# Opening order of a two-layer attention kernel, and where its token period spreads scores and sums ranks

**Profile.** One profiled execution on the slowest core, in us unless ns is written; L12 is line 12 of the kernel. 1 busy time (PEld: TensorE's weight loads), 2 busy tenths in 40 slices (PEclk: granted clock), 3 DMA queues, 4 the chain that ended last, 5 costly groups with the idle time before them and its releaser, 6 DMA issues.

```text
span 1200.0 us, 22507 instructions; the slowest of 8 cores (1186.8 to 1200.0 us)
## 1 busy us (share of the span) xinstructions
PE 1002.5 (84%) x6724; PEld 492.3 (41%) x6724; DVE 724.4 (60%) x1688; ACT 571.8 (48%) x1199; POOL 201.0 (17%) x501
## 2 busy tenths in 40 slices
PE   2699779999998888998888898388858879999994
PEld 1244434444444444444444443243423434444441
DVE  3433668888888887776777766766445620233443
ACT  2465445665655556455454433356555533332121
POOL 2000022122121212121132322110010011022000
PEclk9799889999999999888999998579979989999997
DMA  8960544543444444324248633657576447663011
GB/s 224 177 142 1 115 132 111 126 118 98 115 112 120 108 112 115 80 70 117 63 117 130 135 104 94 136 111 113 93 156 99 69 76 117 106 101 134 36 53 52
DMA packets 135205, 128.60 MB, mean 107 GB/s; under 512 B 106118, under 2 KB 106630, under 8 KB 134320
## 3 DMA queue, kind: packets, MB, share of 16 engines
q1 hardware_dynamic: 116688, 76.60, 26.4%
q0 software_dynamic: 17824, 50.33, 21.4%
q10 hardware_dynamic: 576, 0.24, 0.1%
HBM read 114.56 MB, written 20.97 MB: 113 GB/s over the span
## 4 chain that ended last, share of the span: by engine, by line
PE 50%; DVE 25%; issue 12%; ACT 7%; DMA 3%; DVEq 1%; ACTq 1%; POOL 0%; SPq 0%; POOLq 0%
PE pj L1511 12%; PE pj L1453 11%; PE pOO L1542 7%; PE pj L1461 4%; PE pj L1495 3%; DVE arena L776 3%; PE pj L1768 2%; DVE arena L736 2%; DVE arena L811 2%; DVE arena L763 2%; PE pOO L1768 2%; PE pXY L1768 2%; DVE arena L838 2%; DVE arena L725 2%; DVE arena L995 2%
## 5 line engine op out<-in xcount | busy, mean ns | idle before, releaser
L1453 PE MATMUL pj<-arena 128*128 128x512 bf16 x1280 | 299.3, 389 | 4.7 <-ACT arena L1187 2.1
L1453 PEld LDWEIGHTS pj<-arena 128*128 128x128 bf16 x1280 | 123.9, 100 | 156.3 <-issue 20.9
L1511 PE MATMUL pj<-arena 128*128 128x512 bf16 (+1 forms) x704 | 160.5, 387 | 11.0 <-ACT arena L1222 7.1
L1542 PE MATMUL pOO<-arena 128*128 128x512 bf16 x512 | 135.8, 413 | 21.6 <-ACT arena L1252 12.1
L1461 PE MATMUL pj<-arena 128*128 128x512 bf16 x640 | 152.8, 386 | 0.5 <-ACT arena L1203 0.5
L725 DVE SCALAR_TENSOR_TENSOR arena<-arena 128x512 bf16<-128x512 f32 x128 | 86.2, 689 | 59.8 <-ACT arena L1181 59.5
L1511 PEld LDWEIGHTS pj<-arena 128*128 128x128 bf16 (+1 forms) x704 | 67.9, 99 | 96.5 <-issue 21.2
L1180 ACT ACTIVATE arena<-pj 128x512 f32<-128x512 f32 x128 | 76.0, 594 | 57.0 <-DVE arena L725 32.8
L519 POOL TENSOR_TENSOR arena<-arena 128x1 f32<-128x1 f32 x32 | 6.1, 189 | 530.5 <-DVE arena L759 530.5
L736 DVE TENSOR_TENSOR arena<-pXY,arena 128x512 bf16<-128x512 f32 x128 | 81.8, 681 | 17.1 <-PE pXY L1527 16.9
L1461 PEld LDWEIGHTS pj<-arena 128*128 128x128 bf16 x640 | 61.3, 99 | 69.6 <-issue 5.0
(11 more groups left out here) (192 smaller groups left out, 1528.7 us busy)
## 6 DMA issues: line engine op xcount, KB each, us to landing
arena<-x_in SPq DMA_DIRECT2D x64, 512.0 KB, 4.2
out<-arena SPq DMA_DIRECT2D x32, 512.0 KB, 3.0
arena<-w POOLq DMA_DIRECT2D x23, 256.0 KB, 5.1
arena<-w POOLq DMA_DIRECT2D x10, 512.0 KB, 5.9
arena<-w POOLq DMA_DIRECT2D x5, 1024.0 KB, 21.5
arena<-aqk POOLq DMA_DIRECT2D x16, 256.0 KB, 12.9
arena<-fqk POOLq DMA_DIRECT2D x16, 256.0 KB, 8.7
arena<-av POOLq DMA_DIRECT2D x2, 1024.0 KB, 29.8
```

What stands on the lines that cost most here:

```text
L1453: r = e.matmul(dst[:, 0:512], wa.c(key[2] * 1024 + k * 128, 128), xlnT.c(base + k * 512, 512), start=(k == 0), stop=(k == 7))
L1511: r = e.matmul(dst[0:m, 0:512], src.c(a + k * m, m), xlnT.c(b * 4096 + k * 512, 512), start=(k == 0), stop=(k == 7))
L1542: r = e.matmul((pO5, pO6)[hf][:, 0:512], oT.c(k * 128, 128), wo.c(k * 1024 + hf * 512, 512), start=(k == 0), stop=(k == 7))
```

**Timings so far.**

| what | us |
|---|---|
| time, median of 3 runs | 1201.2 |
| lowest of them | 1201.17 |
| the profiled execution's own time | 1201.61 |
| its span on core 1, the slowest | 1200.0 |
| spans of the other cores | 1186.8 to 1199.8 |
| PE busy in the span | 1002.5 (84%) |
| DVE busy in the span | 724.4 (60%) |
| ACT busy in the span | 571.8 (48%) |
| mean granted TensorE clock, die 0 and die 1 | 0.939, 0.934 |

**Computes.**

```python
def _L0_attn_ref(x, w_qkv, w_out):              # layer 1: causal linear attention
    qkv = jnp.einsum('bld,ed->ble', x, w_qkv)   # 16 heads of 64
    q, k, v = (_phi(qkv[0]), _phi(qkv[1]), qkv[2])      # _phi = elu + 1
    def step(carry, inp):
        S = S + k_t[..., :, None] * v_t[..., None, :]
        z = z + k_t
        num = jnp.einsum('bhde,bhd->bhe', S, q_t)
        den = jnp.maximum(jnp.sum(z * q_t, axis=-1, keepdims=True), EPS)
        return ((S, z), num / den)
    return jnp.einsum('bld,ed->ble', out, w_out)

def _L0_ffn_ref(x, w_router, ...):              # layer 2: on 512 rows of each sequence
    scores = x @ w_router
    _, idx = jax.lax.top_k(scores, CAP)         # CAP = 512
    x_sel = jnp.take_along_axis(x, idx[:, :, None], axis=1)
    # rmsnorm, causal softmax attention, rmsnorm, gated MLP (DFF = 2730), residuals
    return x.at[jnp.arange(Bq)[:, None], idx].set(x_proc)

x = x + _layernorm(_L0_attn_ref(_layernorm(x), ...))
x = x + _layernorm(_L0_ffn_ref(_layernorm(x), ...))
```

**Change tried.** In the opening, the normalising of tiles 0 to 7 becomes one loop: the statistics of tile m run ahead of the shift of tile m-1, and the two statistics buffers alternate. The constant for turning is loaded alone, and the other constants later; the first weight loads wait for other tiles of x than before, and tiles 8 to 10 are loaded later. PE turns tiles 4 to 7 after its first groups, and the first four projections (before: six) are of block 0 alone.

In the token period, the spread scores, rank sums and picks move from `pO5` to the bank of the last pair's state product, `pY`, and spreading and sums come one period later. The comparison (`rank_tile`) goes from behind `mask_A(n, 0)` to ahead of `normalise`. The phi of the period's last q/k group goes into the next period, behind `mask_A(n, 0)`; `scores_A(n, 0)` waits for fewer phis. ScalarE copies the turned output before it evicts the fourth q/k group (tiles 4 on). `out_proj` no longer waits for `keep_scores`.

```diff
@@ START_QK
-START_QK = [("qk", 0, g) for g in range(6)]
-for _i in range(10):
-    START_QK += [("qk", 1, _i), ("qk", 0, 6 + _i)]
-START_QK += [("qk", 1, g) for g in range(10, 16)]
+START_QK = [("qk", 0, g) for g in range(4)]
+for _i in range(12):
+    START_QK += [("qk", 1, _i), ("qk", 0, 4 + _i)]
+START_QK += [("qk", 1, g) for g in range(12, 16)]
@@ sync_program, load_x
-                if m >= 8:
-                    e.wait_ge(s_xln, m - 2 if m >= 11 else 3)
+                if 8 <= m < 11:
+                    e.wait_ge(s_g, GI[("qk", 1, 8)] + 1)
+                elif m >= 11:
+                    e.wait_ge(s_xln, m - 2)
@@ gpsimd_program
-                if g in (1, 2, 3, 4):
-                    e.wait_ge(s_x0[(2, 4, 6, 7)[g - 1]], 16)
+                if g < 6:
+                    e.wait_ge(s_x0[(1, 3, 4, 5, 6, 7)[g]], 16)
@@ vector_program, rank_tile
                 rkp.up(e.scalar_tensor_tensor(oh4.c(0, 128), sbc.c(a, 128), own,
                                               tri.c(128, 128), ALU.is_ge, ALU.mult,
                                               accum_out=rk.c(1, 1)))
-                e.wait_ge(s_rkp, rkp.v)
-                rkp.up(e.scalar_tensor_tensor(oh4.c(0, 128), sbc.c(a, 128), own,
+                rkp.up(e.scalar_tensor_tensor(oh4.c(128, 128), sbc.c(a, 128), own,
@@ vector_program
-            for m in range(4):
+            x_stats(0)
+            for m in range(1, 8):
                 x_stats(m)
-                x_shift(m)
-                if m:
-                    keep_turned(m - 1)
-            keep_turned(3)
-            for i, key in enumerate(START_QK):
+                x_shift(m - 1)
+                if m >= 2:
+                    keep_turned(m - 2)
+            x_shift(7)
+            phi(START_QK[0])
+            keep_turned(6)
+            phi(START_QK[1])
+            keep_turned(7)
+            for key in START_QK[2:]:
                 phi(key)
-                if i < 4:
-                    x_stats(4 + i)
-                    x_shift(4 + i)
-                if 1 <= i < 5:
-                    keep_turned(3 + i)
@@ vector_program, the period
                 mask_A(n, 0)
+                for key in [k_ for k_ in period_groups(n - 1) if k_ in PHI][3:]:
+                    phi(key)
                 if n + 8 < 36:
                     x_shift(n + 8)
-                if n >= 2:
-                    rank_tile(n - 2)
                 if n >= 1:
                     ao_stats(n - 1, 0)
                 mask_A(n, 1)
@@
                 for key in groups[:1]:
                     phi(key)
+                if n >= 3:
+                    rank_add(n - 3, pY, Y_RK)
+                if n >= 2:
+                    keep_scores(n - 2, pY[:, Y_SC:Y_SC + 128])
+                    rank_tile(n - 2)
                 normalise(n)
@@
-                for key in groups[1:]:
+                for key in groups[1:3]:
                     phi(key)
@@
-                if n >= 1:
-
-                    e.wait_ge(s_bc, n)
-                if n >= 2:
-                    e.wait_ge(s_rkmm, (n - 2) - (n - 2) // 16)
                 if 19 <= n < 23:
-                    e.wait_ge(s_pkmm, 4 * (n - 18))
-                if n >= 2:
-                    rank_add(n - 2, pO5, O_RK)
-                if 19 <= n < 23:
-                    add_picks(n == 19, pO5, O_PK, 4 * (n - 18))
+                    add_picks(n == 19, pY, Y_PK, 4 * (n - 18))
                     if n == 22:
                         token_ids(0)
-                if n >= 1:
-                    keep_scores(n - 1, pO5[:, 0:128])
@@ scalar_program, the opening
-            e.dma_start(out=identb.c(0, 128), in_=c_tri[:, 384:512]).then_inc(s_idf, 16)
-            e.dma_start(out=tri.c(0, 384), in_=c_tri[:, 0:384]).then_inc(s_const, 16)
-            e.dma_start(out=idc.c(0, 160), in_=c_idc[:, :]).then_inc(s_const, 16)
-            e.dma_start(out=identf.c(0, 128), in_=c_idf[:, :]).then_inc(s_idf, 16)
+            e.dma_start(out=identb.c(0, 128), in_=c_tri[:, 384:512]).then_inc(s_idb, 16)
             e.wait_ge(s_init, 1)
-            for m in range(4):
+            x_root(0)
+            for m in range(1, 8):
                 x_root(m)
-                x_norm(m)
-            for i, key in enumerate(START_GROUPS):
+                x_norm(m - 1)
+                if m == 7:
+                    evict(START_GROUPS[0])
+            x_norm(7)
+            for i, key in enumerate(START_GROUPS[1:]):
                 evict(key)
@@ scalar_program, the period
-                for key in rest[:-1]:
-                    evict(key)
+                if n < 4:
+                    evict(rest[0])
                 turned_o(n)
-                for key in rest[-1:]:
+                for key in rest[1 if n < 4 else 0:]:
                     evict(key)
@@ tensor_program
             def scores_A(n, r):
                 if r == 0:
-                    wait_phi(e, ("qk", blk, 15))
+                    wait_phi(e, ("qk", blk, 11))
                     if n:
                         e.wait_ge(s_on, n)
                         e.wait_ge(s_S7, n - n // 16)
-                else:
+                    if 20 <= n < 24:
+                        e.wait_ge(s_pk, n - 19)
+                else:
+                    wait_phi(e, ("qk", blk, 15))
                     e.wait_ge(s_Am, 2 * n + 1)
@@ out_proj
-                    if m:
-                        e.wait_ge(s_sb, m)
-                    else:
+                    if m == 0:
                         e.wait_ge(s_wo, 16)
@@ state
+                        if pair == 7 and par == 0 and n >= 2:
+                            e.wait_ge(s_sb, n - 1)
+                            if n >= 4:
+                                e.wait_ge(s_rank, (n - 3) - (n - 3) // 16)
@@ turn_x
                 if m == 0:
-                    e.wait_ge(s_idf, 32)
+                    e.wait_ge(s_idb, 16)
@@ the opening
             for i, key in enumerate(START_GROUPS):
                 group(key)
-                if 1 <= i < 5:
-                    turn_x(3 + i)
+                if i == 0:
+                    turn_x(4)
+                    turn_x(5)
+                if i in (1, 2):
+                    turn_x(5 + i)
@@ the period
-                for key in qks[:3]:
+                for key in qks[:1]:
+                    group(key)
+                if n >= 2:
+                    e.wait_ge(s_Am, 2 * n + 2)
+                    spread_scores(n - 2, pY[:, Y_SC:Y_SC + 128])
+                if n >= 3:
+                    rank_sums(n - 3, pY, Y_RK, False)
+                for key in qks[1:3]:
                     group(key)
                 attend(n)
                 state(n)
@@
-                if n >= 1:
-                    spread_scores(n - 1, pO5[:, 0:128])
-                if n >= 2:
-                    rank_sums(n - 2, pO5, O_RK, False)
                 if 19 <= n < 23:
+                    e.wait_ge(s_S7, n)
                     for c in range(4 * (n - 19), 4 * (n - 19) + 4):
-                        pick(0, c, gm if c % 4 < 3 else oh4, pO5, O_PK)
+                        pick(0, c, gm if c % 4 < 3 else oh4, pY, Y_PK)
@@ after the periods: vector_program, tensor_program
+            rank_add(29, pY, Y_RK)
+            keep_scores(30, pY[:, Y_SC:Y_SC + 128])
             rank_tile(30)
...
+            spread_scores(30, pY[:, Y_SC:Y_SC + 128])
+            rank_sums(29, pY, Y_RK, False)
             out_proj(31, 0)
```

More of the change, by code:

```diff
@@ L220, in build_program @@
         cst = small(4)
-        xst = small(12)
+        xst = small(24)
         xmv, xln_, xrs, xnb = small(4), small(1), small(2), small(2)
@@ L306, in start_bank @@
             return (pXYb, pOOb)[(m % 4) // 2][:, (m % 2) * 1024:(m % 2) * 1024 + 1024]
-        Y_S7, O_RK, O_PK = 0, 128, 144
+        Y_S7, Y_SC, Y_RK, Y_PK = 0, 128, 256, 272
         def sem(n):
             return ctx.enter_context(nc.semaphore(n))
-        s_const, s_idf = sem("s_const"), sem("s_idf")
+        s_const, s_idf, s_idb = sem("s_const"), sem("s_idf"), sem("s_idb")
         s_wqk = [sem(f"s_wqk{g}") for g in range(16)]
@@ L681, in x_stats @@
                     buf, a = sel_slot(m)
-                e.bn_stats(xst.c(0, 6), buf.c(a, 512))
-                e.bn_stats(xst.c(6, 6), buf.c(a + 512, 512)).then_inc(s_xbs, 1)
+                i = (m % 2) * 12
+                e.bn_stats(xst.c(i, 6), buf.c(a, 512))
+                e.bn_stats(xst.c(i + 6, 6), buf.c(a + 512, 512)).then_inc(s_xbs, 1)
                 e.wait_ge(s_xbs, m + 1)
                 if m < 32:
-                    e.bn_aggr(xmean.c(2 * m, 2), xst.c(0, 12)).then_inc(s_xst, 1)
+                    e.bn_aggr(xmean.c(2 * m, 2), xst.c(i, 12)).then_inc(s_xst, 1)
                     return
                 k = m - 32
-                asc.up(e.bn_aggr(mvsel.c(2 * k, 2), xst.c(0, 12)))
+                asc.up(e.bn_aggr(mvsel.c(2 * k, 2), xst.c(i, 12)))
                 e.wait_ge(s_as, asc.v)
@@ L1283, in state_copy @@
                 ins.then_inc(s_Sbd, 1)
```

(25 more changed lines are left out.)

**After the run.** The edit saved 4.5% of the run time.

| what | before | after |
|---|---|---|
| time, median, us | 1201.2 (of 1201.17, 1201.2, 1215.6); 1203.3 in 7 later runs, beside the experiments | 1150.8 (of 1147.37, 1150.83, 1158.29) |
| ratio of the times, against the first three runs of before, 95% interval | | 0.9554, 0.9424 to 0.9683 |
| span of the slowest core in the profile, us | 1200.0 | 1145.8 |
| first token period's marker, median of 8 cores, us | 132.5 | 115.5 |
| from the first to the last marker, median, us | 598.2 | 558.9 |

The marker is a small operation that GpSimd does once in each token period (`x1_bias`), so 32 markers bound 31 periods. One run of 1286.72 us, with the four cores of one die at a granted clock of 0.79, is left out, as are such runs of the experiments. The opening gives 17.0 us, the periods 39.3 us, and the part behind them takes back about 3 us.

What follows compares the result with a forecast made beforehand. The prediction took the opening and token periods to be bound by TensorE with holes in it. From 1201 us it took 18 for the opening and 36 for the periods, giving 1147 us, between 1126 and 1172 us.

Steps and rivals of the forecast that it cites:

- 18 us from the opening: Opening: overlapping statistics, roots and norms readies eight tiles near 31 us, not 54; it ends near 94 us, not 115.
- 36 us from the token periods: Token periods: of 46 us of TensorE waits addressed, some 36 us were expected to be gained.
- 1 to 2 us: After the last period: the picks' serialised add and one more rank step cost 1 to 2 us.
- late weights and a slow first clock: Opening: a little was left for these in counting 18 us of gain.
- Three waits of TensorE: Token periods: waits for residual (24.0 us), copied turned output (12.1) and kept scores (9.5), together 46 us addressed.
- The length forecast for a period: Token periods: from about 19.1 us to near 18 us each, with DVE only about 1 us short of it.
- The step that failed: Token periods: the comparison, 1.41 us at nine tiles plus three short operations, moved behind the residual, falls into DVE's attention wait.
- The way to a slower kernel that was named: Periods: DVE limits, late normalise stalls the state product 1.5 us in 28 periods, near 1228 us; slower by over 2%: 0.02.

**Why the prediction was right, and which steps of it were not.**

The forecast was 1147 us, as 18 us from the opening and 36 us from the token periods. Measured: 1150.8 us, with the first period beginning 17.0 us earlier and the 31 periods 39.3 us shorter. The part behind the periods took back about 3 us; the forecast named 1 to 2 us for it and left them out of its sum.

**The main cause.** In the kernel before, the output projection that opens each period on TensorE hung on the end of VectorE's and ScalarE's work of the period before. ScalarE copied the turned output only behind the eviction of the fourth q/k group and of a v group, and that q/k eviction waited for a phi that VectorE made behind the router's score; the projection waited besides for the kept scores, VectorE's last work. The chain in the kernel before (timeline of ScalarE in the period whose projection starts at 306.85 us):

```profile
304.22 0.60 ACT L1180 ACTIVATE arena<-pj 128x512 f32<-128x512 f32 x1 [1.08 <-DVE arena L725]
304.72 0.59 ACT L1181 ACTIVATE arena<-pj 128x512 f32<-128x512 f32 x1
305.19 0.60 ACT L1203 CAST arena<-pj 128x512 bf16<-128x512 f32 x1
305.66 1.05 ACT L1252 COPY arena<-pOO 128x1024 bf16<-128x1024 bf16 x1
```

ScalarE idles 1.08 us for a phi (L725), evicts, and only at 305.66 us begins a copy whose input TensorE had ready by 303.6 us. The change cuts both links: on core 3 the projection's two waits together fell from 21.5 to 2.9 us. The attention's wait for the residual fell besides, from 23.1 to 12.7 us. The tenth period falls from 18.60 to 17.05 us. The largest of its parts, by what its undoing costs, is the early copy: with the copy put back behind the two evictions the periods took 604.4 us instead of 558.9, more than the 598.2 of the kernel before. That is what a late copy costs where the comparison stands ahead of the router's score; what the early copy would give the kernel before by itself was not run.

**The opening, forecast at 18 us: right in size, by an allowance that covered another error.** With the new opening alone the kernel took 1184.4 us, ratio 0.9842, and its periods were as before (597.3 against 598.2 us), so that gain is separate and kept. The forecast let TensorE run without gaps from near 31 us, with eight tiles normalised and 36 projections left, to 94 us. The last turning ended near 35 us: TensorE did the first projection, of 3.57 us, ahead of turning tiles 4 and 5, and VectorE stood still for 3.06 us until it could copy the turned tile 4. The gap-free run starts at 34.80 us with three projections done, against 54.67 us with five; 19.9 us less two projections of 1.73 us are 16.4 us. I had expected 21 us and taken 3 off for late weights and a slow first clock. Late weights the trace does not show: from 36 to 96 us TensorE was busy throughout at a granted clock of 1.00. A slow start it does show, in the first projection's 3.57 us for 8 matmuls that take 1.89 us later.

**The periods, forecast at 36 us: near in sum, partly by luck, with a wrong account of it.** Three waits of TensorE were counted as addressed, 46 us in all: 24.0 for the residual, 12.1 for the copied output, 9.5 for the kept scores. Of the 24.0 us, 13.4 belong to three waits ahead of 172 us, in the first periods, which have no q/k projections to cover the residual; the change leaves them (12.7 us in three waits after). So about 32 us could be had and not 46. On core 3 the three waits fell from 44.6 to 15.6 us, by 29.0, of a gain of 37 us in that core's periods. All of TensorE's idle time there fell by 28.9 us (72.2 to 43.3), so the other waits cancel out, and the remaining 8 us are busy time: 525.9 us before and 517.7 after for the same 4120 matmuls, at a mean granted clock of 0.95 and 0.96. The forecast had no term for busy time, and it came down from 46 to 36 us without saying what for. The length forecast for a period, near 18 us, was also too cautious: 17.0 to 17.5 us for most of those up to the sixteenth.

**The step that failed: that the moved comparison would fall into VectorE's wait for the attention and so cost nothing there.** That wait is shorter than the comparison. In the kernel before it was, in the period of ScalarE's lines above, 1.12 us (11.9 us in 11 waits between 200 and 400 us):

```profile
299.36 0.24 DVE L804 TENSOR_SCALAR arena<-pOO 128x6 f32<-128x6 f32 x2 [1.12 <-PE pXY L1568]
```

The comparison of eight tiles with its short operations takes 2.4 us in the changed kernel. With that one edit in the kernel before, it took 1229.8 us, ratio 1.0211 (1.0172 to 1.0250): slower. The residual came in time, but router, score and phis came later by the comparison, the copied output with them, and the wait of the projection for that copy grew from 12.0 to 24.2 us. TensorE's idle time in the periods grew by 12.7 us and its busy time by 18.7 us, the latter at a granted clock of 0.92 instead of 0.95. With the copy early as well it took 1230.5 us, because the kept scores took the copy's place as the last thing to come (31.0 us of waits on the same core). In the changed kernel, where neither the copy nor the kept scores hang on VectorE's tail, the new place is worth something: with the comparison put back the periods took 14.7 us more, and the median time was 9.3 us longer.

**A part that the forecast left out, and one that it had nearly right.** The forecast does not name the move of the fourth phi into the next period; with that phi put back in its own period the changed kernel's periods took 29.9 us more. The kept scores it counted at 9.5 us of waits; put back in the projection's bank, they cost 12.4 us of period. The four edits, each put back alone in the changed kernel, sum to 102.5 us of period (45.5 + 29.9 + 14.7 + 12.4), or 85.4 us by median times (41.0 + 26.1 + 9.3 + 9.0), where all together the periods gained 39.3: they are not separate gains, and the copy alone, put back, costs as much as all of them together gave.

**The way to a slower kernel that was named**, the comparison pushing the denominators past TensorE's covering projections, did not come: in the changed kernel turning waits 2.9 us in 8 times for the normalised output, on core 3, against 1.2 us in 4 before. With the comparison moved alone it waits 4.8 us in 7 times, the smaller part of what that edit lost. By its own terms, 1201 - 18 + 28 x 1.5, that way ends at 1225 us; the forecast said 1228.

**A period that got longer.** Period 24 takes 24.50 us after, against 22.36 before. In it VectorE takes the statistics of the first gathered tile; in the changed kernel it reaches them 1.1 us sooner after GpSimd has issued the transfer, and the transfer takes 1.2 us longer (on core 3), so it waits 3.96 us instead of 1.65. Masking and the moved phi stand behind them, and TensorE's second local scores wait 5.72 us instead of 2.61. The forecast had no term for this.

**What stays open.** Which of the edits would be enough in the kernel before was not run: of the forward steps only the opening, the comparison and the comparison with the copy were. The part behind the periods is 2.3 to 6.6 us longer on six cores and 1.4 and 2.2 us shorter on the other two. The step ahead of it that now spreads and sums one period more would fit the longer ones, but that is argued, not shown.

**What to carry to other kernels.**

- When two engines hand work round in a loop, find what the first instruction of the next round waits for, and move that (here one copy of 1.05 us) ahead of everything that nobody waits for soon. A wait's length in the profile is not what cutting it is worth: two small waits on the same tail take each other's place, so cut all links to the tail at once, and try the edits together before any is thrown out by itself.
- Before summing up a wait in the profile, split it by stage: here more than half of the longest wait lay in three periods that the change could not help.

**What the runs showed of the hardware that was not expected.**

A hole of about 2 us in TensorE can cost more than its length. In the kernel before, with holes of 0.86 to 1.24 us in the stretch from 200 to 400 us, the granted clock stayed at 1.00. With the copy late a hole of 2.14 us was followed by a stretch at 0.81 and one at 0.50, which is the level of 1.2 GHz, and 8 matmuls of 512 columns took 2.78 us instead of 1.90; the mean clock from 200 to 400 us was 0.94. On core 3 nine holes of 2.1 to 2.6 us lie in that stretch. Behind seven of them the clock fell to the lower level (0.50 to 0.55 over 2 us), and these periods took 20.7 to 21.0 us; behind two it stayed at 1.00, and these took 19.1 and 19.4 us. In the changed kernel, without such holes, the same periods took 17.0 to 17.4 us. So a hole of about 2 us cost its own 2 us and, where the clock fell, 1.4 to 1.7 us more. Why it fell behind some of them and not behind others was not found.

The Trainium skill, page "TensorE: Matmul & The Clock Gate", section "HAM oscillation — how this bites in real kernels", tells of a kernel whose waits between bursts of matmuls set the clock back each time, so that every burst starts cold. The traces with the late copy and with the comparison moved alone agree in part, with windows at 0.50 and the mean of 0.94 in both: the clock fell behind seven of nine such waits in the first and six of nine in the second (1.7 to 2.3 us long), not behind each.
